# Squaring in halves: moving a change of partitions from the Ln to the squares of the second layer norm

## The chip, the core and the metric

The kernel runs on one core of a Trainium2 chip. A core has TensorE (PE, matrix products; its weight loads are shown apart as PEld), VectorE (DVE), ScalarE (ACT), GpSimd (POOL) and SyncE (SP, which here only issues DMAs). Each engine works through its own list of instructions in order; semaphores tie the lists together. SBUF and PSUM are on-chip memories with 128 partitions; PE writes to PSUM only. The metric is the time of one execution in device microseconds (us). A "run" below is one timed execution.

## The reference, cut to what matters

The input is 32 images of 56 x 56 pixels with 48 channels. Layer 0 is a convolution whose weights depend on the image; layer 1 is a block of shifted window attention followed by a convolutional feed-forward part. The change lies in layer 1, in its second layer norm:

```
x = shortcut + o                    # o: attention output, projected, windows put back
y = _layer_norm(x, ln2_g, ln2_b)    # mean and variance over the 48 channels of a pixel, eps 0.001
y = conv3x3(y, w_ffn1) ...          # feed-forward
def _layer_norm(x, g, b):
    mu = mean(x, axis=-1); var = var(x, axis=-1)
    return (x - mu) * rsqrt(var + EPS) * g + b
```

## The kernel before

Three functions run one behind the other: `layer0` (to about 450 us), `attention` (to about 2260 us) and `feed_forward`. The changed code is in `attention`.

`attention` handles 128 chunks. A chunk is one row of 8 windows of 7 x 7 pixels in two images at once, 392 pixels each. Channels are on partitions: one image has partitions 0 to 47, the other 64 to 111 (`C` = 48, `BO` = 64, `PP` = 112, `T2` = 392). Partitions 48 to 63 are unused and hold zeros.

Work is staggered over chunks by hand. `each_chunk` calls, per engine, a `body(n, ...)` that does the scores, exps and transposes of chunk n, the value products of n and n - 1, the first layer norm of chunk n + 2, and the projection, residual and second layer norm of chunk n - 2. The first four and last four bodies are written out; the rest are two loops of two bodies each. Order within an engine is exactly the order of calls in `body`.

The second layer norm of chunk n - 2 goes like this. Its products are `crossed`: PE reads one image's partitions and writes its result into the other image's; they are issued alternately with the `straight` ones of the first layer norm, which keep the image's partitions.

1. PE, `centers`: the centring matrix times xo, crossed, into bank 1 of `ps_m`. xo itself has its images swapped, as the projection before it was crossed, so the centred values are in the natural order again.
2. ACT, `centered2`: L947 copies them to `xc2`; L950 squares them into `sq2` and raises `squared2`.
3. PE, `variances`: waits for `squared2` (L662, L669 and L670 with `sq`): the sum over channels of sq2, crossed, into the same bank. The sums are thus swapped against `xc2`.
4. ACT, `ln2`: L954 and L955 take Ln(sum/48 + eps), each from one image's partitions of `ps_m` into the other's of `lnv2`, which undoes the swap. `ln2_done` tells PE that the bank is free.
5. ACT, `rsqrt2`: L961 computes exp(-0.5 Ln) into `rstd2`. POOL, `normalize2` (L618), multiplies, ACT applies the affine part (L965), SP stores y.

Neighbours that the prediction speaks of: on ACT the exps of the scores (L932), the copies of the transposed probabilities to `pt` (`transposed`, L939), the copy of attention outputs to `ot` (`outputs`, L924), the keys `ks` (L909), the Ln of the first layer norm (L892). On PE the scores (L683), the transposes of probabilities (L699), the queries of the next chunk with the projection (`queries_and_projection`, L662 with `h`), which wait for `h_done`, `ot_set` and `ln2_done`, and the transposes of v (`value_rows`, L769), which wait for `pt_set` because they write the same PSUM tile `ps_t`. On DVE the masked value rows `vs` (L1122) and the normalized `h` (L1086). On POOL the keys spread over heads (`kex`, L596) and two of the four subtractions of the maximum (L590). In the other stages: L314 of `layer0` (a Gelu from 32 partitions into another 32), and in `feed_forward` L1424 (a copy within partitions 0 to 63 at even steps, within 64 to 127 at odd ones) followed by L1433 (partitions 0 to 47).

Of the kernel before, what the change touches and what calls it, by code (L numbers as in the profile page):

```python
# [23 lines left out]
ACT = mybir.ActivationFunctionType  # L24
AX = mybir.AxisListType

B, H, W, C = 32, 56, 56, 48
# [22 lines left out]
BO = 64  # L50
PP = BO + C
T2 = WS * W
# [353 lines left out]
def attention(nc, x1s, pack, x2s, ys):  # L406
# [7 lines left out]
    with ctx:  # L414
        def sb(name, shape, dtype=F32):
            return ctx.enter_context(nc.sbuf_tensor(name, shape, dtype))

        def sem(name):
            return ctx.enter_context(nc.semaphore(name))
# [4 lines left out]
        bias = sb("bias", [QP, 2, 2, HN])  # L424
# [16 lines left out]
        xc2, sq2, lnv2, rstd2 = sb("xc2", [PP, T2]), sb("sq2", [PP, T2]), sb("lnv2", [PP, T2]), sb("rstd2", [PP, T2])  # L441
# [5 lines left out]
        ps_m = ctx.enter_context(nc.psum_tensor("ps_m", [128, 2, 512], F32))  # L447
# [18 lines left out]
        center2_mm, squared2, var2_mm, ln2_done, rstd2_done, ymul_done, y_set = (  # L466
            sem("center2_mm"), sem("squared2"), sem("var2_mm"), sem("ln2_done"), sem("rstd2_done"),
            sem("ymul_done"), sem("y_set"))
# [4 lines left out]
        def w(name):  # L473
            return PACK2.at(cw, name)
# [5 lines left out]
        def each_chunk(body):  # L480

            split = (RC - 1) * pairs // 2
            last = CHUNKS // 2
            for m in range(EDGE):
                body(2 * m, m, 0, 0)
                body(2 * m + 1, m, 1, 0)
            for low, start, end in ((0, EDGE, split), (1, split, last - EDGE)):
                with body.engine.Fori(start, end) as m:  # L490
                    body(m * 2, m, 0, low)
                    body(m * 2 + 1, m, 1, low)
            for m in range(last - EDGE, last):
                body(2 * m, m, 0, 1)
                body(2 * m + 1, m, 1, 1)

        def has(n, ahead):

            return not isinstance(n, int) or 0 <= n + ahead < CHUNKS

        def by_head(tile):
            return tile[:, :, :].rearrange("q i (h k) -> q (i h) k", h=HEADS)
# [68 lines left out]
        @block.gpsimd  # L571
        def _(pool):
            for a in range(2):
                ins = pool.memset(xin[a][:, :, :], 0.0)
            ins.then_inc(xin_zeroed, 1)
            for a in range(2):
                pool.memset(xres[a][:, :, :], 0.0)
                pool.memset(y[a][:, :, :], 0.0)
            ins = pool.memset(lnv2[:, :], 0.0)
            ins.then_inc(zeroed, 1)  # L580
            pool.wait_ge(weights_in, 16)
            for a in range(2):

                ins = pool.tensor_copy(vs[a][:, :, 2 * HD:VW],
                                       w("couple").unsqueeze(1).to_broadcast([2 * N, 2 * NWC * (HEADS // 2), 2]))
            ins.then_inc(vones_set, 1)

            def shift(n, d):
                pool.wait_ge(max_done, n * DUOS + d + 1)
                pool.tensor_tensor(by_head(s_sb[d]), by_head(s_sb[d]),  # L590
                                   mx[d][:, :, :].rearrange("q i h -> q (i h)").unsqueeze(2).to_broadcast([QP, 2 * HEADS, N]),
                                   ALU.subtract).then_inc(pool_shifted, 1)

            def keys(a, wins):
                for win in wins:
                    ins = pool.tensor_tensor(kex[a][:, win, :, :],  # L596
                                             ks[:, win, :].unsqueeze(1).to_broadcast([PP, HEADS, N]),
                                             w("head").unsqueeze(2).to_broadcast([PP, HEADS, N]), ALU.mult)
                    if win % 2 == 1:
                        ins.then_inc(kex_set, 1)  # L600

            def twice(n):

                pool.wait_ge(v_copied, n + 1)
                pool.nop(nofuse=True)
                pool.tensor_copy(v[:, :, 1, :], v[:, :, 0, :]).then_inc(v_twice, 1)

            def before_keys(n):

                pool.wait_ge(k_set, n + 1)  # L610
                if has(n, -2):
                    pool.wait_ge(s_mm, n * DUOS - DUOS)

            def normalize2(n, m, a):
                pool.wait_ge(rstd2_done, n + 1)
                if has(n, -2):
                    pool.wait_ge(y_out[a], m * 32)
                pool.tensor_tensor(y[a][:, :, 1:1 + W], xc2[:, :].rearrange("c (r n) -> c r n", r=WS),  # L618
                                   rstd2[:, :].rearrange("c (r n) -> c r n", r=WS), ALU.mult).then_inc(ymul_done, 1)

            def body(n, m, a, low):
                if has(n, 1):
                    before_keys(n + 1)
                    keys(1 - a, (0, 1))
                shift(n, 1)
                if has(n, 1):
                    twice(n + 1)
                    keys(1 - a, range(2, 6))
                shift(n, 3)
                if has(n, 1):  # L630
                    keys(1 - a, range(6, NWC))
                if has(n, -2):
                    normalize2(n - 2, m - 1, a)

            twice(0)
            before_keys(0)
            keys(0, range(NWC))
            body.engine = pool
            each_chunk(body)
            last = CHUNKS // 2 - 1  # L640
            normalize2(CHUNKS - 2, last, 0)
            normalize2(CHUNKS - 1, last, 1)
# [231 lines left out]
        def _(act):  # L874
# [68 lines left out]
            def centered2(n):  # L943
                act.wait_ge(center2_mm, n + 1)
                if has(n, -1):
                    act.wait_ge(ymul_done, n)
                act.activation(xc2[:, :], ps_m[0:PP, 1, 0:T2], ACT.Copy)  # L947
                if has(n, -1):
                    act.wait_ge(var2_mm, n)
                act.activation(sq2[:, :], ps_m[0:PP, 1, 0:T2], ACT.Square).then_inc(squared2, 1)  # L950

            def ln2(n):
                act.wait_ge(var2_mm, n + 1)
                act.activation(lnv2[BO:PP, :], ps_m[0:C, 1, 0:T2], ACT.Ln, bias=w("eps")[0:C, :], scale=1 / C)  # L954
                act.activation(lnv2[0:C, :], ps_m[BO:PP, 1, 0:T2], ACT.Ln, bias=w("eps")[BO:PP, :], scale=1 / C).then_inc(ln2_done, 1)  # L955

            def rsqrt2(n):
                act.wait_ge(ln2_done, n + 1)
# [9 lines left out]
            def body(n, m, a, low):  # L968
# [19 lines left out]
                if before2:  # L988
                    centered2(n - 2)
# [8 lines left out]
                if before2:  # L998
                    ln2(n - 2)
                    rsqrt2(n - 2)  # L1000
# [20 lines left out]
            y_affine(n - 3, 1)  # L1021
            transposed(n - 1, 3)
            centered2(n - 2)
            outputs(n - 1)
            ln2(n - 2)
            rsqrt2(n - 2)
            y_affine(n - 2, 0)
            centered2(n - 1)
            ln2(n - 1)
            rsqrt2(n - 1)  # L1030
            y_affine(n - 1, 1)
# [622 lines left out]
```

## Time and profile before

| what | value |
|---|---|
| runs | 3346.29, 3347.68, 3348.07 us; median 3347.68 |
| the profiled execution | 3346.29 us, its span 3344.5 us |
| PE busy | 3142.6 us, 94% of the span |
| PE weight loads | 1982.7 us, 59% |
| DVE busy | 2603.2 us, 78% |
| ACT busy | 2314.4 us, 69% |
| POOL busy | 1914.7 us, 57% |

Busy times are sums over the whole span, of stages with different limits. PE's matmuls overlap, and their ends are modelled. In timeline rows the first number is the start in us from the span's start, the second the duration (of several merged instructions the whole, with xN at the end); then engine, line, operation, written tile <- read tiles, shapes as partitions x elements; in brackets, where given, how long the engine was idle before it and who released it. Starts and durations are rounded to 0.01 us, so a distance may be off by 0.01.

### The profile page before, as it was taken

The page shows a single profiled execution, that of the slowest core. Times are in us where ns is not written, and L with a number is a line of the kernel's source. Part 1 is how long each engine was busy: PE and PEld are TensorE (multiplying, and loading weights), DVE is VectorE, ACT ScalarE, POOL GpSimd, SP SyncE. Part 2 cuts the span into 40 slices and gives each one's busy share as a digit, 9 for nine tenths or more (in the row PEclk, how much of TensorE's full clock was granted, in tenths as well). Part 3 has the DMA queues.
Part 4 walks back from the last instruction along what each step waited for, and adds up shares of the span by engine and source line. Part 5 has one row for each costly group of instructions (what it writes and reads, how often), then busy time and mean ns, then how long its engine had stood idle before and what let it go on. Part 6 is the DMA issues. An engine that isn't in the chain of part 4 may idle for free. (4 is left out here: it accounts for less than half of the span.)

```text
span 3344.5 us, 98870 instructions
## 1 busy us (share of the span) xinstructions
PE 3142.6 (94%) x35124; PEld 1982.7 (59%) x35124; DVE 2603.2 (78%) x4249; ACT 2314.4 (69%) x4196; POOL 1914.7 (57%) x2059
## 2 busy tenths in 40 slices
PE   6988878999999999999999999986999999999998
PEld 2664464666566666666666666653666666666665
DVE  4535535788878888888888888866999999999998
ACT  3414415888888888888888888873666666666665
POOL 1101115777777777777777777753555555555554
PEclk8988887999999999999999999988999999999999
DMA  4412121221121112111211121116665665656563
GB/s 125 116 40 77 58 71 25 49 47 44 44 49 46 44 44 49 45 44 45 48 45 44 45 48 46 44 38 111 100 115 100 108 110 98 117 96 117 94 116 57
DMA packets 235801, 230.41 MB, mean 69 GB/s; under 512 B 118064, under 2 KB 230704, under 8 KB 232624
## 3 DMA queue, kind: packets, MB, share of 16 engines
q1 hardware_dynamic: 235696, 229.19, 34.2%
q8 instruction: 44, 0.72, 0.1%
q14 instruction: 61, 0.50, 0.1%
HBM read 151.32 MB, written 77.76 MB: 68 GB/s over the span
## 5 line engine op out<-in xcount | busy, mean ns | idle before, releaser
L596 POOL TENSOR_TENSOR kex<-ks,cw 112x294 f32<-112x294 f32 x1024 | 741.6, 749 | 286.6 <-ACT ks L909 286.6
L1066 DVE TENSOR_TENSOR s<-ps_s,bias 113x588 f32<-113x588 f32 x512 | 390.6, 763 | 124.8 <-PE ps_s L683 124.6
L1311 POOL TENSOR_TENSOR ya_lo<-ya,ya_hi 128x464 fp32r<-128x464 f32 x224 | 284.2, 1269 | 312.6 <-DVE ya_hi L1481 230.8
L699 PE MATMUL ps_t<-cw,s 113*98 113x113 f32 x3072 | 402.5, 268 | 0.6 <-ACT pt L939 0.6
L1317 POOL TENSOR_TENSOR hid_a_lo<-hid_a,hid_a_hi 128x448 fp32r<-128x448 f32 x224 | 298.8, 1334 | 180.7 <-ACT hid_a_hi L1408 180.7
L1073 DVE TENSOR_REDUCE mx<-s 113x12 f32<-113x588 f32 x512 | 390.5, 763 | 13.3
L699 PEld LDWEIGHTS ps_t<-cw,s 113*98 113x98 f32 x3072 | 290.4, 128 | 185.0 <-issue 180.6
L714 PEld LDWEIGHTS ps_o<-vs,pt 98*49 98x49 f32 x12288 | 305.7, 126 | 148.7 <-issue 141.7
L932 ACT ACTIVATE s<-s 113x588 f32<-113x588 f32 x512 | 345.2, 688 | 50.5 <-POOL s L590 50.5
L683 PE MATMUL ps_s<-kex,q 48*49 48x294 f32 x4096 | 372.4, 421 | 0.0
L939 ACT ACTIVATE pt<-ps_t 98x588 f32<-98x588 f32 x512 | 337.6, 659 | 15.2 <-PE ps_t L699 12.1
L1484 DVE TENSOR_TENSOR yb_sp<-yb,yb_sp 48x464 fp32r<-48x464 f32 x224 | 340.1, 1518 | 7.8
L714 PE MATMUL ps_o<-vs,pt 98*49 98x18 f32 x12288 | 330.4, 199 | 3.0 <-ACT pt L939 1.5
L1354 PE MATMUL ps_b<-ya,cw 128*64 128x448 f32 x1344 | 278.6, 549 | 31.4 <-DMA yb<-y_chunks 31.4
L590 POOL TENSOR_TENSOR s<-s,mx 113x588 f32<-113x588 f32 x256 | 300.0, 1172 | 11.8 <-DVE mx L1073 11.8
L618 POOL TENSOR_TENSOR y<-xc,rstd 112x392 f32<-112x392 f32 x128 | 184.7, 1443 | 185.8 <-ACT rstd L961 185.8
L1415 ACT ACTIVATE hid_b<-ps_b,cw 128x448 f32<-128x448 f32 x112 | 81.2, 725 | 279.8 <-PE ps_b L1356 279.8
L1368 PE MATMUL ps_a<-ya_hi,wa_hi 128*128 128x448 f32 x672 | 261.5, 389 | 0.0
L1368 PE MATMUL ps_a<-ya_hi,wa_lo 128*128 128x448 f32 x672 | 249.8, 372 | 0.0
L1368 PE MATMUL ps_a<-ya_lo,wa_hi 128*128 128x448 f32 x672 | 249.7, 372 | 0.0
L1122 DVE TENSOR_TENSOR vs<-ps_t,cw 98x384 f32<-98x384 f32 x256 | 131.0, 553 | 129.7 <-PE ps_t L769 129.7
L1404 ACT ACTIVATE hid_a<-ps_a,cw 128x448 f32<-128x448 f32 x224 | 162.3, 724 | 100.1 <-PE ps_a L1370 100.1
(174 smaller groups left out, 7353.3 us busy)
## 6 DMA issues: line engine op xcount, KB each, us to landing
ya<-y_chunks SPq DMA_DIRECT2D x64, 532.9 KB, 6.4
y_chunks<-y SPq DMA_DIRECT2D x256, 76.1 KB, 1.9
xin<-x_chunks SPq DMA_DIRECT2D x256, 73.5 KB, 2.6
xres<-x_chunks SPq DMA_DIRECT2D x256, 73.5 KB, 2.0
x_chunks<-xo SPq DMA_DIRECT2D x256, 73.5 KB, 1.8
out<-xr SPq DMA_DIRECT2D x32, 588.0 KB, 5.3
yb<-y_chunks SPq DMA_DIRECT2D x96, 177.6 KB, 8.3
xr<-x_chunks SPq DMA_DIRECT2D x32, 514.5 KB, 5.7
```

Of the source, the lines that this page charges most:

```text
L590: pool.tensor_tensor(by_head(s_sb[d]), by_head(s_sb[d]), mx[d][:, :, :].rearrange("q i h -> q (i h)").unsqueeze(2).to_broadcast([QP, 2 * H ...
L596: ins = pool.tensor_tensor(kex[a][:, win, :, :], ks[:, win, :].unsqueeze(1).to_broadcast([PP, HEADS, N]), w("head").unsqueeze(2).to_broadc ...
L683: mm = pe.matmul(ps_s[BO * u:BO * u + N, img, 0:HN], q[a][group, win, :], kex[a][group, win, :, :].rearrange("c h k -> c (h k)"), start=Tr ...
L699: mm = pe.transpose(ps_t[0:2 * N, i, j * 2 * BO:j * 2 * BO + QP], s_sb[d][:, i, part], w("ident"))
L714: mm = pe.matmul(ps_o[BO * img:BO * img + N, (i * (HEADS // 2) + j) * VW:(i * (HEADS // 2) + j + 1) * VW], pt[win // 2][:, img, j, win % 2 ...
L932: act.activation(s_sb[d][:, :, :], s_sb[d][:, :, :], ACT.Exp).then_inc(exp_done, 1)
L939: act.activation(pt[d][:, :, :, :, :].rearrange("q i j u n -> q i (j u) n"), ps_t[0:2 * N, :, 0:HEADS * BO].rearrange("q i (g n) -> q i g ...
L1066: dve.tensor_tensor(s_sb[d][:, :, :], ps_s[0:QP, :, 0:HN], bias[:, low, int(d == DUOS - 1), :].unsqueeze(1).to_broadcast([QP, 2, HN]), ALU ...
L1073: dve.tensor_reduce(mx[d][:, :, :].rearrange("q i h -> q (i h)"), by_head(s_sb[d]), AX.X, ALU.max).then_inc(max_done, 1)
L1317: pool.tensor_tensor(hid_a_lo[:, T % 4, :], hid_a[:, T % 2, :], hid_a_hi[:, T % 4, :], ALU.subtract).then_inc(a_lo_set, 1)
L1368: pe.matmul(bank[:, 0:T1], weights[:, kw, :], pixels(image[:, :], c, kw), start=kw == 0 and i == 0, stop=False)
L1484: dve.tensor_tensor(yb_sp[BO:PP, px], yb[a][0:C, px], yb_sp[0:C, px], ALU.subtract).then_inc(y_b_set, 1)
```

## The change

The swap of the two images' partitions moves from the Ln to the squares. The square becomes two instructions, each from one image's partitions of `ps_m` into the other's of `sq2`; the variances' product, crossed, then lands in the order of `xc2`, and one Ln over all 112 partitions takes the place of two over 48. As the halves no longer write partitions 48 to 63 of `sq2`, the zeroing at the start is of `sq2` and not of `lnv2`.

```diff
@@ -576,7 +576,7 @@
             for a in range(2):
                 pool.memset(xres[a][:, :, :], 0.0)
                 pool.memset(y[a][:, :, :], 0.0)
-            ins = pool.memset(lnv2[:, :], 0.0)
+            ins = pool.memset(sq2[:, :], 0.0)
             ins.then_inc(zeroed, 1)
@@ -947,12 +947,12 @@
                 act.activation(xc2[:, :], ps_m[0:PP, 1, 0:T2], ACT.Copy)
                 if has(n, -1):
                     act.wait_ge(var2_mm, n)
-                act.activation(sq2[:, :], ps_m[0:PP, 1, 0:T2], ACT.Square).then_inc(squared2, 1)
+                act.activation(sq2[BO:PP, :], ps_m[0:C, 1, 0:T2], ACT.Square)
+                act.activation(sq2[0:C, :], ps_m[BO:PP, 1, 0:T2], ACT.Square).then_inc(squared2, 1)
 
             def ln2(n):
                 act.wait_ge(var2_mm, n + 1)
-                act.activation(lnv2[BO:PP, :], ps_m[0:C, 1, 0:T2], ACT.Ln, bias=w("eps")[0:C, :], scale=1 / C)
-                act.activation(lnv2[0:C, :], ps_m[BO:PP, 1, 0:T2], ACT.Ln, bias=w("eps")[BO:PP, :], scale=1 / C).then_inc(ln2_done, 1)
+                act.activation(lnv2[:, :], ps_m[0:PP, 1, 0:T2], ACT.Ln, bias=w("eps"), scale=1 / C).then_inc(ln2_done, 1)
```

Only ACT's list changes its order. The middle of a body of the main loop, between the copy of xc2 (L947, 112 partitions) and the copy of the outputs to `ot` (L924):

```order
 L939 ACTIVATE pt<-ps_t 98x588
 L947 ACTIVATE xc<-ps_m 112x392
-L950 ACTIVATE sq<-ps_m 112x392
+L950 ACTIVATE sq<-ps_m 48x392
+L951 ACTIVATE sq<-ps_m 48x392
 L924 ACTIVATE ot<-ps_k 112x8x7x7
 L936 REGISTER_ALU
```

One instruction more stands ahead of the `ot` copy. The end of the same body on ACT, between the last two exps (L932) and the wrap of the next input (L880):

```order
 L929 REGISTER_ALU
 L932 ACTIVATE s<-s 113x588 x2
-L954 ACTIVATE lnv<-ps_m,cw 48x392
-L955 ACTIVATE lnv<-ps_m,cw 48x392
+L955 ACTIVATE lnv<-ps_m,cw 112x392
 L961 ACTIVATE rstd<-lnv 112x392
 L880 ACTIVATE xin<-xin 112x7x3
```

One instruction fewer stands ahead of `rstd2` (L961), and what is called L954 before is gone. On PE and DVE the rows are the same as before; on POOL only the tile of one memset differs.

## Rows read from the trace of the kernel before

**Rows 1.** Busy time in a stretch: engine by engine with instruction counts, clock, DMA.

```profile
553.00:2210.00 1657.00, 1603.76 (x27791) 1007.54 (x27789) 1341.54 (x2357) 1460.86 (x2851) 1226.56 (x1488) 1.00 0.19 45
```

**Rows 2.** List of waits: engine line, waited for; us in total, times, longest.

```profile
PEld ps_t L769 <- ACT pt L939: 83.7, 120, 0.7
...
PE ps_m L662 <- ACT lnv L955: 25.4, 91, 0.6
```

**Rows 3.** Timeline of PE: start us, us, line, tiles; a chunk and its neighbours.

```profile
1194.47 0.71 PE L683 MATMUL ps_s<-kex,q 48*49 48x294 f32 x8
...
1210.73 0.51 PE L662 MATMUL ps_m<-h,wqs 48*64 48x392 f32 x1 [0.33 <-ACT lnv L955]
...
1218.65 0.77 PE L699 MATMUL ps_t<-cw,s 113*98 113x113 f32 x6
1219.38 0.51 PE L662 MATMUL ps_m<-sq,cw 48*64 48x392 f32 x1
...
1220.28 0.97 PE L769 MATMUL ps_t<-cw,v 112*98 112x112 f32 x8
1221.19 0.71 PE L683 MATMUL ps_s<-kex,q 48*49 48x294 f32 x8
...
1223.04 0.79 PE L699 MATMUL ps_t<-cw,s 113*98 113x113 f32 x6
...
1929.08 0.71 PE L683 MATMUL ps_s<-kex,q 48*49 48x294 f32 x8
```

**Rows 4.** Timeline of ACT, the same columns, the same chunk.

```profile
1207.92 1.35 ACT L932 ACTIVATE s<-s 113x588 f32<-113x588 f32 x2
1209.30 0.58 ACT L954 ACTIVATE lnv<-ps_m,cw 48x392 f32<-48x392 f32 x1
1209.89 0.58 ACT L955 ACTIVATE lnv<-ps_m,cw 48x392 f32<-48x392 f32 x1
...
1214.03 0.58 ACT L909 ACTIVATE ks<-ps_k,bks 112x392 f32<-112x392 f32 x1
...
1217.26 0.69 ACT L932 ACTIVATE s<-s 113x588 f32<-113x588 f32 x1 [0.36 <-POOL s L590]
...
1218.40 0.49 ACT L947 ACTIVATE xc<-ps_m 112x392 f32<-112x392 f32 x1
1218.78 0.50 ACT L950 ACTIVATE sq<-ps_m 112x392 f32<-112x392 f32 x1
1219.15 0.55 ACT L924 ACTIVATE ot<-ps_k 112x392 f32<-112x392 f32 x1
1219.55 0.68 ACT L939 ACTIVATE pt<-ps_t 98x588 f32<-98x588 f32 x1
1220.29 0.59 ACT L892 ACTIVATE lnv<-ps_m,cw 112x392 f32<-112x392 f32 x1
```

**Rows 5.** Timeline of POOL, after the keys of that chunk.

```profile
1214.77 1.32 POOL L596 TENSOR_TENSOR kex<-ks,cw 112x294 f32<-112x294 f32 x2 [2.16 <-ACT ks L909]
1216.05 1.17 POOL L590 TENSOR_TENSOR s<-s,mx 113x588 f32<-113x588 f32 x1
```

**Rows 6.** Timeline of DVE, normalized rows after the value rows.

```profile
1221.39 1.02 DVE L1122 TENSOR_TENSOR vs<-ps_t,cw 98x384 f32<-98x384 f32 x2 [0.96 <-PE ps_t L769]
...
1223.01 0.60 DVE L1086 TENSOR_TENSOR h<-xc,rstd 112x392 f32<-112x392 f32 x1
```

**Rows 7.** Timeline of ACT in the first and the last stage.

```profile
150.79 2.56 ACT L314 ACTIVATE mid<-pa,cw 32x448 f32<-32x448 f32 x4
...
2805.73 0.58 ACT L1424 ACTIVATE hid_b_sp<-hid_b 64x448 fp32r<-64x448 f32 x1
2806.21 0.66 ACT L1433 ACTIVATE xr<-xr,cw 48x448 f32<-48x448 f32 x1
...
2808.82 0.57 ACT L1424 ACTIVATE hid_b_sp<-hid_b 64x448 fp32r<-64x448 f32 x1
2809.43 0.67 ACT L1433 ACTIVATE xr<-xr,cw 48x448 f32<-48x448 f32 x1
```

## The prediction

> **What bounds the kernel now.** I read the table of stretches first. From 553 to 2210 us, the attention stage, PE is busy 1603.76 of 1657.00 us at a granted clock of 1.00, ACT 1460.86, DVE 1341.54 and POOL 1226.56 [rows 1]. Only this stage holds the changed code; what lies around it is the same work. PE looks like the bound, but its busy time is of overlapped matmuls, so the question is what it waits for. The list of waits gives one wait of weight inside the stage: the matmuls at L662 (queries and projection) wait for the Ln at L955 91 times, 25.4 us in total; the transposes at L769 have their weight load held by the pt copy of L939 120 times [rows 2].
>
> The second point makes me distrust "PE bound", so I walked through one chunk, first on PE and then on ACT. The period: the scores of L683 start at 1194.47, 1221.19 (two bodies later) and 1929.08 [rows 3]. That is 26.72/2 = 13.36 us a body, and 734.61 us for 55 bodies, again 13.36.
>
> In the body, follow what releases what. At 1210.73 PE starts the queries, 0.33 us idle, released by L955, which ended at 1210.47 [rows 3, 4]. Keys follow; their ACT copy L909 releases POOL at 1214.77 after 2.16 us idle [rows 5]; POOL then works without a gap, and its subtraction L590 releases ACT at 1217.26 after 0.36 us idle [rows 4]. From 1217.26 ACT does not rest: exp, pt copy (L939), xc2 copy (L947), squares (L950), ot copy (L924), pt copy (L939). Each ends as PE needs it: the squares end at 1218.78 + 0.50 = 1219.28 and PE's variances start at 1219.38; the pt copy ends at 1219.55 + 0.68 = 1220.23 and PE's value rows (L769) start at 1220.28 [rows 3, 4]. The distances, 0.10 and 0.05 us, are the length of a hand-over. So this stretch of ACT stands on the loop too, without any idle time of PE telling of it.
>
> Without the wait at 1210.73 this loop would last: queries 1210.73 to value rows 1220.28, 9.55; value rows to the transposes of L699 at 1223.04, 2.76; from transposes to the next group at PE's own pace 0.73, as L699 at 1218.65 to L662 at 1219.38. Sum 13.04 us. The wait at the queries therefore costs 13.36 - 13.04 = 0.32 us a body, and the loop through ACT has no more slack than that.
>
> **What the change adds.** The squares of L950 (112 partitions, one instruction) become two of 48 partitions, each from one half of PSUM into the other half of SBUF. Does half the partitions mean half the time? No: the Ln of 48 partitions (L954) took 0.58 us and the Ln of 112 partitions (L892) 0.59 [rows 4]. I take 0.50 us for each half square, as L950.
>
> The start-to-start distances matter more than the durations. L947 to L950 is 1218.40 to 1218.78, 0.38, though L947 takes 0.49; L950 to L924 is 0.37, though it takes 0.50 [rows 4]. Neighbours on ACT overlap by 0.11 to 0.13 us. But L954 to L955 is 1209.30 to 1209.89, 0.59 for a 0.58 us instruction, and the exp pair that began at 1207.92 and took 1.35 ends at 1209.27, 0.03 before L954 [rows 4]: no overlap on either side. What these have in common with the new squares is that the partitions at which they read or write differ from their neighbour's. Two rows outside the stage separate this from the function and the size. L1424 writes partitions 0 to 63 at even steps and 64 to 127 at odd ones, and L1433 after it works from partition 0. After the even one (2805.73 + 0.58 = 2806.31) L1433 starts at 2806.21, overlapping by 0.10; after the odd one (2808.82 + 0.57 = 2809.39) it starts at 2809.43, with a gap of 0.04 [rows 7]. And the four L314, which cross partitions, took 2.56 us together, 0.64 each [rows 7].
>
> **A rule against this.** The Trainium skill (ScalarE: Activation LUTs, What ACT_TABLE_LOAD costs) states that back-to-back ACTIVATEs overlap by about 93 ns. The rows agree for neighbours on the same partitions and not for the pairs just named. By that rule the added instruction would cost about 0.4 us; that is a rival below, with its own numbers from rows.
>
> So before: L947 to L924 0.75 us (1218.40 to 1219.15). After: 0.49 + 0.03 + 0.50 + 0.01 + 0.50 + 0.03 = 1.56, with gaps of 0.03 where the exp met L954 and 0.01 where L954 met L955. The insertion is 0.81 us. The wait on var2_mm stays where it is. Queued behind it are L924 and L939, both 0.81 later. PE's variances come (0.49 + 0.03 + 0.50 + 0.01 + 0.50) - (0.38 + 0.50) = 0.65 later; PE needs 0.90 from variances to value rows in either case, so these would be 0.65 late by PE and are 0.81 late by the pt copy: 0.81 counts.
>
> **What the change removes.** L954 and L955 become one Ln. From the end of the exps (1209.27) to the end of L955 (1210.47) are 1.20 us; after, the full Ln of 0.59 overlaps its neighbour by some 0.10, as L950 does: 0.49. The Ln is done 0.71 earlier against the exps. But the exps themselves stand against PE's later value rows, and the wait at the queries was only 0.32. What is late next there? PE's own order (13.04 above), and h. L1086 on DVE ends at 1223.01 + 0.60 = 1223.61 [rows 6], 3.33 us after the value rows at 1220.28 on which its chain hangs, while PE's own pace gives 2.76 + 0.73 = 3.49. The hand-over at a group that waits took 0.10 (squares to variances) to 0.26 (L955 at 1210.47 to 1210.73), so h gives 3.43 to 3.59. I take 3.53, nearer the middle: 0.04 over PE's pace. The bounds are 0 and 0.10. L618 on POOL and L961 only come earlier relative to the queries.
>
> The memset of POOL changes its tile and not its size (112x392): nothing.
>
> **The sum.** New loop: 13.04 + 0.81 + 0.04 = 13.89. Against 13.36 that is +0.53 us a body. Chunks 0 to 125 pass the squares inside a body, and the last two bodies lack the neighbouring chunks' work that makes the loop tight, so 124 bodies: +66 us. The two drained chunks add 0.65 and give back about the same: 0. The profiled execution took 3346.29 us, 1.8 more than its span of 3344.5, and it is the fastest of the three runs; their median is 3347.68, 1.4 more. So 3346.3 + 66 = 3412 for an execution like the profiled one, and 3413 for the median of runs, which I forecast. One hundredth of a microsecond in the loop is 1.2 us of this. The likeliest case's own range: h free and one of the three boundaries still overlapping (0.81 - 0.13 = 0.68, loop 13.72, +45) gives 3392; h at its upper bound gives 13.95, +73, 3421.
>
> **The rivals.**
> 1. *The half squares overlap like their neighbours.* For: L947, L950, L924 all do, and the function stays Square or Copy. Against: L954, L955, L314 and the odd L1424. Then the insertion is 0.38, the loop 13.04 + 0.38 + 0.04 = 13.46, +0.10 a body, 12 us: 3360 (3355 with h free, 3367 with h at its bound). 14%. (By the Trainium skill's page ScalarE: Activation LUTs, section What ACT_TABLE_LOAD costs, this is the case to expect; the rows bear it out only where the partitions stay the same.)
> 2. *Faster: the insertion disappears and the removed wait stays won.* The mechanism is the Ln at the queries: it is the only wait on which PE is seen idle. It decides if the two squares together lengthen ACT's stretch by under 0.32 us, for instance if each cost half, so that nothing is added: loop 13.04 (13.08 with h), -0.28 to -0.32, 35 to 40 us less: 3310. For: the seen wait is there. Against: the 0.58 and 0.59 of the two sizes of Ln, and the constant 0.10 and 0.05 of the hand-overs. 5%.
> 3. *The two cancel.* Some partial overlap and a late h, with an insertion near the 0.32 of the wait: within 7 us of before. 5%.
>
> **How the numbers follow.** Likeliest case 76%. A change of 0.2%, 6.7 us, is what a measurement can tell here. Faster: rival 2, 5%. The same: rival 3 and the low end of rival 1, 7%. Slower: the rest, 88%. The range has to reach down into rival 1, whose centre is 3360, to leave out no more than 2 in 10 with safety: 3358 to 3424, its upper end from the bound 3421 and a little for the tail.
>
> **What would show it.** The timeline of ACT: L950 and L951 near 0.50 us each, with starts 0.51 apart (rival 1: 0.38); L951 to L924 0.53. The distance L947 to L924: 1.56 (rival 1: 1.13). Scores to scores 13.89. PE then idles before the variances, about 0.65 us, and again before L769, 0.16, both put down to ACT; the wait on the Ln is gone from the list, and h of L1086 takes its place with a few hundredths. ACT's busy time stays about as it was. The prediction is wrong if PE keeps starting the variances 0.73 us after the transposes: then that stretch had slack. It would be too low if PE's new idle time cost it its granted clock of 1.00.

## The result and the profile after

The changed kernel takes 3405.01 us (median of three, 3398.68 to 3407.35), against 3347.68 before: 1.0169 times as long, with a 95% interval of 1.0145 to 1.0192. Its profiled execution took 3408.9 us with a span of 3407.0. The busy times of the page and the stretch of attention answer to those shown of before ([rows 1] for the second):

```profile
PE 3144.9 (92%) x35124; PEld 1981.8 (58%) x35124; DVE 2619.1 (77%) x4249; ACT 2320.6 (68%) x4196; POOL 1860.1 (55%) x2059
...
553.00:2210.00 1657.00, 1547.77 (x26873) 970.01 (x26872) 1312.86 (x2280) 1417.14 (x2755) 1132.57 (x1437) 1.00 0.18 44
```

ACT has as much to do as before and yet shows less in this stretch, 1417.14 us for 1460.86. The loop has become longer and fewer bodies fit: 1460.86 us over 1657/13.36 bodies is 11.78 us each, 1417.14 over 1657/13.83 is 11.83. PE is the same at 12.93 and 12.92. The granted clock is still 1.00. So nothing costs more work to speak of; something stands in the way of the next thing.

PE's timeline of one body after the change, with the scores of the next one and of the one behind it:

```profile
1214.05 0.78 PE L699 MATMUL ps_t<-cw,s 113*98 113x113 f32 x6
1215.40 0.51 PE L662 MATMUL ps_m<-sq,cw 48*64 48x392 f32 x1 [0.57 <-issue]
...
1216.44 0.98 PE L769 MATMUL ps_t<-cw,v 112*98 112x112 f32 x8
1217.34 0.71 PE L683 MATMUL ps_s<-kex,q 48*49 48x294 f32 x8
...
1231.17 0.71 PE L683 MATMUL ps_s<-kex,q 48*49 48x294 f32 x8
...
1244.99 0.71 PE L683 MATMUL ps_s<-kex,q 48*49 48x294 f32 x8
```

Scores to scores is 13.83 us in both bodies, for 13.36 in [rows 3]. Transposes to variances is 1.35 us where it was 0.73, and variances to value rows 1.04 where it was 0.90. ACT and its two neighbours in the same body:

```profile
1213.80 0.49 ACT L947 ACTIVATE xc<-ps_m 112x392 f32<-112x392 f32 x1
1214.30 0.49 ACT L950 ACTIVATE sq<-ps_m 48x392 f32<-48x392 f32 x1
1214.81 0.49 ACT L951 ACTIVATE sq<-ps_m 48x392 f32<-48x392 f32 x1
1215.32 0.53 ACT L924 ACTIVATE ot<-ps_k 112x392 f32<-112x392 f32 x1
1215.74 0.64 ACT L939 ACTIVATE pt<-ps_t 98x588 f32<-98x588 f32 x1
...
1218.54 0.57 ACT L955 ACTIVATE lnv<-ps_m,cw 112x392 f32<-112x392 f32 x1
1219.13 0.53 ACT L961 ACTIVATE rstd<-lnv 112x392 f32<-112x392 f32 x1
...
1220.43 0.95 DVE L1079 TENSOR_TENSOR s<-s,mx 113x588 f32<-113x588 f32 x1
...
1219.74 1.01 POOL L618 TENSOR_TENSOR y<-xc,rstd 112x392 f32<-112x392 f32 x1 [1.14 <-ACT rstd L961]
```

L947 to L924 is 1.52 us for 0.75 in [rows 4]. The two squares take 0.49 each at half the partitions, and start 0.51 apart, so neither half nor overlap helps. The hand-overs that gave ACT's part in the loop away are there again: the squares end at 1215.30 and the variances start at 1215.40 (0.10); the pt copy ends at 1216.38 and the value rows start at 1216.44 (0.06).

The waits of the whole span:

```profile
POOL kex L596 <- ACT ks L909: 419.0, 127, 10.9
...
PEld ps_t L769 <- ACT pt L939: 99.6, 120, 0.8
PE ps_m L662 <- issue: 92.2, 248, 1.1
...
ACT pt L939 <- PE ps_t L699: 52.5, 137, 3.8
```

The wait on the Ln of L955 [rows 2] is gone, as it should be. The new idle of 0.57 us a body before the variances is not put down to ACT but to "issue", 92.2 us in 248 times where before had 21.0 in 124: who reads only for names of engines misses PE's largest new idle.

Set out as a ledger of one body, in medians of even and odd bodies, the loop has three legs: scores to the xc2 copy (L947), that copy to the ot copy (L924), and from there to the next scores. "First subtraction" is DVE's of the first group (L1079 in before), to which the experiments lead.

```
                         loop   to L947   L947-L924   to scores   first subtraction
before                  13.36    10.57       0.75        2.03       0.77
after                   13.83    10.28       1.52        2.02       0.96 / 1.05
difference              +0.47    -0.28      +0.77       -0.01
```

The first leg is 0.28 us shorter and the middle one 0.77 longer. Over 124 bodies the difference is 58 us; from the scores of chunk 2 to those of chunk 125, 123 bodies, the traces show 1642.6 us before (553.6 to 2196.2) and 1700.0 after (554.2 to 2254.2), 57.4 more. The start adds 0.6 us and what follows 4.5 (1148.3 to 1152.8). Of these 4.5 only 0.3 are in `feed_forward`, whose code is the same (from its first product at L1354 to the end 1056.4 us before and 1056.7 after); 0.5 are in the last two bodies and 3.8 between the last scores and that product, where the last chunks drain. There PE's granted clock fell from 1.00 (2.4 GHz) to 0.50 (1.2 GHz) 7.1 us after the last scores, and in before 16.4 us after them; in the 21.8 us from the last scores it was 0.66 in the mean and 0.88 in before, and ACT waited there up to 1.9 us for PE's transposes, for 0.7 in before. In the traces of the twelve further kernels it fell 14.6 to 18.6 us after the last scores, so the early fall stands in this one trace, and why it came early is open.

### The profile page after: what moved, and what is told of

It reads as the page before. It is cut to its first block and busy times, and to the rows that moved or that the text cites. A ratio compares the mean times of both kernels' runs of the same rounds, so it can differ in the third digit from the quotient of the medians.

```text
span 3407.0 us, 98870 instructions
## 1 busy us (share of the span) xinstructions
PE 3144.9 (92%) x35124; PEld 1981.8 (58%) x35124; DVE 2619.1 (77%) x4249; ACT 2320.6 (68%) x4196; POOL 1860.1 (55%) x2059
## 5 line engine op out<-in xcount | busy, mean ns | idle before, releaser
L1073 DVE TENSOR_REDUCE mx<-s 113x12 f32<-113x588 f32 x512 | 391.1, 764 | 13.3
L932 ACT ACTIVATE s<-s 113x588 f32<-113x588 f32 x512 | 338.7, 685 | 48.6 <-POOL s L590 48.5
L590 POOL TENSOR_TENSOR s<-s,mx 113x588 f32<-113x588 f32 x256 | 299.6, 1170 | 16.2 <-DVE mx L1073 16.2
L1354 PE MATMUL ps_b<-ya,cw 128*64 128x448 f32 x1344 | 278.9, 549 | 31.2 <-DMA yb<-y_chunks 31.2
L1079 DVE TENSOR_TENSOR s<-s,mx 113x588 f32<-113x588 f32 x256 | 228.9, 894 | 8.8
```

What stands on the lines that cost most here:

```text
L590: pool.tensor_tensor(by_head(s_sb[d]), by_head(s_sb[d]), mx[d][:, :, :].rearrange("q i h -> q (i h)").unsqueeze(2).to_broadcast([QP, 2 * H ...
L932: act.activation(s_sb[d][:, :, :], s_sb[d][:, :, :], ACT.Exp).then_inc(exp_done, 1)
L1073: dve.tensor_reduce(mx[d][:, :, :].rearrange("q i h -> q (i h)"), by_head(s_sb[d]), AX.X, ALU.max).then_inc(max_done, 1)
L1354: mm = pe.matmul(bank, by_column[:, tap, HA:HID], pixels(ya[a][:, :], c, tap), start=tap == 0, stop=False)
```

## The experiments

### The removal alone

One Ln, one square, no swap; what remains is the removal:

```diff
-act.activation(lnv2[BO:PP, :], ps_m[0:C, 1, 0:T2], ACT.Ln, bias=w("eps")[0:C, :], scale=1 / C)
-act.activation(lnv2[0:C, :], ps_m[BO:PP, 1, 0:T2], ACT.Ln, bias=w("eps")[BO:PP, :], scale=1 / C).then_inc(ln2_done, 1)
+act.activation(lnv2[:, :], ps_m[0:PP, 1, 0:T2], ACT.Ln, bias=w("eps"), scale=1 / C).then_inc(ln2_done, 1)
```

> One full square in its old place and one full Ln, nothing swapped back, so the variances of the two images are exchanged in the output. It is the removal by itself. Theory A (the stretch of ACT ahead of the value rows sets the loop, and the one Ln frees PE's start of the queries): the loop falls from 13.36 to 13.04 to 13.08 us a body, 124 bodies, 35 to 40 us less, 3308 to 3313 us. Rival (the second Ln was hidden, PE's wait is only booked there): 13.3 and more, 3340 to 3348 us.

Measured: 3326.11 us (3324.37 to 3328.06), 0.9939 of before [0.9918, 0.996]. Loop 13.22, by turns 13.16 and 13.29. The sign is as expected, the size is not: 0.13 us of the 0.28 to 0.32. Neither the 13.04 to 13.08 of the expectation nor the 13.3 of its rival came. The timeline shows what is late now:

```profile
1204.73 1.02 POOL L618 TENSOR_TENSOR y<-xc,rstd 112x392 f32<-112x392 f32 x1 [0.65 <-ACT rstd L960]
...
1205.22 1.16 DVE L1078 TENSOR_TENSOR s<-s,mx 113x588 f32<-113x588 f32 x1
...
1206.42 0.69 ACT L932 ACTIVATE s<-s 113x588 f32<-113x588 f32 x1 [0.17 <-DVE s L1078]
```

DVE's subtraction takes 1.16 us (1.08 in the other body) in place of 0.77, and ACT's exp waits for it. With the Ln done earlier, POOL's product L618 now starts 0.49 us ahead of the subtraction; in the body of before it started behind it and was itself the longer one (1.50 us). The subtraction ends 0.63 us after L618 does (1205.75, 1206.38), as if it had begun its work only then.

### Three ways to add a square

All three have the single Ln and differ in what is inserted. A second full square into a spare tile:

```diff
+act.activation(spare[:, :], ps_m[0:PP, 1, 0:T2], ACT.Square)
 act.activation(sq2[:, :], ps_m[0:PP, 1, 0:T2], ACT.Square).then_inc(squared2, 1)
```

> As the kernel with the Ln alone, but with a second full square of 112 partitions ahead of the first, into a spare tile: the same count of ACT instructions as the changed kernel, all on the same partitions. Variances exchanged as there. Theory A (an overlap with the neighbour is lost only where the first partition read or written differs): squares 0.38 us apart, loop 13.42 to 13.46, 3355 to 3362 us. Rival B (any second square of the same PSUM bank follows without overlap): L947 to L924 1.52 us, loop 13.83, about 3405 us.

Two squares of 48 partitions, both at partitions 0 to 47:

```diff
-act.activation(sq2[:, :], ps_m[0:PP, 1, 0:T2], ACT.Square).then_inc(squared2, 1)
+act.activation(spare[0:C, :], ps_m[0:C, 1, 0:T2], ACT.Square)
+act.activation(sq2[0:C, :], ps_m[0:C, 1, 0:T2], ACT.Square).then_inc(squared2, 1)
```

> Two squares of 48 partitions, both from and to partitions 0 to 47, the first into a spare tile; the upper image is left out of the squares, and the variances are exchanged. Theory A: the first partition stays 0 throughout, so they overlap, 0.38 us apart, loop 13.42 to 13.46, 3355 to 3362 us. Rival C (instructions on fewer partitions than their neighbour do not overlap): as the changed kernel, 0.50 us apart, loop 13.83, about 3405 us. Rival B as C.

The two halves, each straight onto its own partitions:

```diff
-act.activation(sq2[:, :], ps_m[0:PP, 1, 0:T2], ACT.Square).then_inc(squared2, 1)
+act.activation(sq2[0:C, :], ps_m[0:C, 1, 0:T2], ACT.Square)
+act.activation(sq2[BO:PP, :], ps_m[BO:PP, 1, 0:T2], ACT.Square).then_inc(squared2, 1)
```

> Two squares of 48 partitions, partitions 0 to 47 into 0 to 47 and 64 to 111 into 64 to 111, one full Ln; variances exchanged. No instruction reads one half and writes the other, but the first partition changes from instruction to instruction. Theory A in its form 'a change of the first partition is enough': L947 to L950 overlaps (both begin at 0), so 0.38, L950 to L951 0.50, L951 to L924 0.51: L947 to L924 1.39, loop 13.70, 3389 us. Rival D (it is crossing from one half to the other within an instruction that stops the overlap): 1.13 us, loop 13.44, 3357 us. Rival B or C: 1.52 us, 13.83, 3405 us.

Measured: 3367.67, 3370.67 and 3376.69 us, one execution each, beside 3347.97 for before; loops 13.55, 13.53 and 13.69. The third time is some 9 us short for its loop: chunk 0 to chunk 2 took 28.3 us in that execution and 37.2 to 38.6 in before, after and the two beside it, as the granted clock rose to 1.00 at 529.9 us and not at 549 to 557. So I compare the loops. ACT's timeline of the two squares at partition 0:

```profile
1205.04 0.49 ACT L948 ACTIVATE xc<-ps_m 112x392 f32<-112x392 f32 x1
1205.41 0.48 ACT L951 ACTIVATE spare<-ps_m 48x392 f32<-48x392 f32 x1
1205.79 0.48 ACT L952 ACTIVATE sq<-ps_m 48x392 f32<-48x392 f32 x1
1206.17 0.52 ACT L925 ACTIVATE ot<-ps_k 112x392 f32<-112x392 f32 x1
```

and of the straight halves:

```profile
1211.85 0.49 ACT L947 ACTIVATE xc<-ps_m 112x392 f32<-112x392 f32 x1
1212.23 0.48 ACT L950 ACTIVATE sq<-ps_m 48x392 f32<-48x392 f32 x1
1212.72 0.49 ACT L951 ACTIVATE sq<-ps_m 48x392 f32<-48x392 f32 x1
1213.24 0.53 ACT L924 ACTIVATE ot<-ps_k 112x392 f32<-112x392 f32 x1
```

Read the distances of the starts. At the same first partition they are 0.37, 0.38, 0.38, whether the neighbour has 48 partitions or 112 (the kernel with the spare full square shows 0.38 three times too). Between the halves the distance is 0.49, and from the upper half back to the ot copy 0.52, while the first half, which starts where its neighbour did, still overlaps (0.38). No instruction here crosses partitions within itself. What costs the overlap is therefore the step from one first partition to another between neighbours. The added square costs 0.38, 0.38 and 0.64 us from L947 to L924, and 0.77 in the changed kernel, which has three such steps for two.

The loop of the third, 13.69, is the 13.70 expected. The first two kept their overlap as expected, but their loops came out 0.1 above the 13.42 to 13.46. The loops do not grow by as much as the middle leg over the removal alone: 0.33, 0.31 and 0.47, and 0.61 for the changed kernel. The ledger shows where the rest is:

```
                         loop   to L947   L947-L924   first subtraction
removal alone           13.22    10.43       0.76        1.08 / 1.16
+ full square           13.55    10.38       1.13        1.10 / 1.19
+ two at partition 0    13.53    10.40       1.13        1.11 / 1.19
straight halves         13.69    10.28       1.39        0.96 / 1.05
after                   13.83    10.28       1.52        0.96 / 1.05
```

As the insertion grows, the first leg shrinks by up to 0.15 us: POOL's L618 hangs on ACT's chain and starts 2.56 and 2.71 us after the scores in the removal alone, 2.40 and 2.49 in the changed kernel, and is so out of DVE's way sooner. The first leg is no longer there than without any meeting (10.32, next section). That the earlier L618 is the whole reason is argued, not shown.

### The meeting of DVE and POOL, taken away

The removal alone, with the exp into `rstd2`, on which L618 waits, moved behind the first pt copy of the next body:

```diff
 if before:
     transposed(n - 1, 2)
+if has(n, -3):
+    rsqrt2(n - 3)
...
 if before2:
     ln2(n - 2)
-    rsqrt2(n - 2)
```

> The kernel with the Ln alone, but the exp that gives rstd2 (and with it the start of POOL's product y, L618) stands after the first pt copy of the next body. Variances exchanged as there. In the kernel with the Ln alone the loop was 13.22 us where 13.08 had been expected; L618 then started 0.4 to 0.5 us before DVE's first subtraction and that subtraction took 1.1 to 1.2 us where it took 0.77 before. Theory E (POOL's product, when it is first, holds DVE up; the late subtraction holds the exp, the next pt copy and the keys): L618 now starts after the subtraction, which takes 0.77 us again, loop 13.09, 3308 to 3314 us. Rival F (the loop is 13.22 for another reason, the hand-over of h or PE's own order): loop stays 13.20 to 13.25, 3326 us or a little more.

Measured: 3314.78 us (3312.64 to 3320.96), 0.99 of before [0.9856, 0.9944]. Loop 13.11.

```profile
1199.85 0.77 DVE L1080 TENSOR_TENSOR s<-s,mx 113x588 f32<-113x588 f32 x1
...
1200.57 1.02 POOL L618 TENSOR_TENSOR y<-xc,rstd 112x392 f32<-112x392 f32 x1 [1.85 <-ACT rstd L960]
```

The subtraction is back at 0.77, the product at 1.02, and the first leg at 10.32. The loop lost the wait on the Ln (0.25 us a body against before) once the meeting was out of it. So the gain that the removal alone lacked had gone to this meeting; that moving the exp also changed ACT's order at the end of the body is a part that this run does not separate. The alternating bodies of the swap by halves, further below, do: their order is the same, and only who starts first differs.

### The squares alone, both Ln kept

The straight halves put into the kernel of before, whose two Ln go on doing the swap; the output is that of before:

```diff
-act.activation(sq2[:, :], ps_m[0:PP, 1, 0:T2], ACT.Square).then_inc(squared2, 1)
+act.activation(sq2[0:C, :], ps_m[0:C, 1, 0:T2], ACT.Square)
+act.activation(sq2[BO:PP, :], ps_m[BO:PP, 1, 0:T2], ACT.Square).then_inc(squared2, 1)
```

> The kernel before with its square in two halves, 0 to 47 into 0 to 47 and 64 to 111 into 64 to 111; the two Ln stay. It is the addition by itself, output unchanged. Against the run with such squares and one Ln (13.69 us) it has only the second Ln more. Theory A with E (with the longer ACT stretch the exps and the Ln are no longer POOL's but follow the pt copy, so the second Ln comes to PE only 0.0 to 0.2 us late, and a later L618 spares DVE): loop 13.76, about 3398 us. Rival (the two terms of the sum are independent of each other, 13.36 + 0.64): loop 14.00, 3427 us.

Measured: 3402.64 us beside 3348.76, one execution. Loop 13.80 for 13.76 expected, nearly that of the changed kernel. The independent sum (before plus 0.64) would have been 14.00 and is refuted. PE's wait on the Ln is gone from the list of waits although both Ln are still there, and the first leg is 10.39 for 10.57. The variances start 1.04 us ahead of the value rows, for 0.90 in before, so the first layer norm's Ln and with it the exps and the two Ln come earlier against the scores: the last Ln ends 2.49 us after them, for 2.64 and 2.71. The insertion thus covers by itself most of the wait that the change was to remove.

The same halves with one Ln gave 13.69. So the second Ln is worth 0.11 us once the squares are split, and without the split 0.13 as it stands (13.36 against 13.22) and 0.25 with the meeting taken away (13.11).

### Work moved out of the loop: the affine behind keys and values

ACT's y affine (L965) stands between the second pt copy and the keys on which POOL waits. It is moved behind keys and values, in before and in after:

```diff
-if has(n, -3):
-    y_affine(n - 3, 1 - a)
 if after:
     keys(n + 1)
     value_columns(n + 1)
+if has(n, -3):
+    y_affine(n - 3, 1 - a)
```

> The kernel before with one move: ACT's affine part of y (L965, 0.71 us, 0.61 from start to start) stands after the keys and values instead of before them, in the 1.0 us in which ACT waits for PE's centring. Output unchanged. Theory A (the loop runs through ACT's pt copy, keys, POOL's kex, exp, pt, squares): keys and all that follows 0.61 us earlier against PE; PE's own order with the hand-over of h and the two Ln is next: loop 13.1 (13.0 to 13.2), 3315 to 3325 us. Rival (PE is the bound and its one wait for the Ln the only loss): the Ln keeps its distance, loop 13.3 to 13.4, 3340 to 3350 us.

> The changed kernel with the same move of L965. Output unchanged. Theory A (its loop of 13.83 is ACT's stretch in full): loop 13.83 - 0.6 = 13.23, 3331 us. Rival (PE's new idle time before the variances is booked to ACT, but the loop is elsewhere): 13.7 to 13.83, 3390 to 3405 us.

Measured: before with the move 3336.34 us (3322.89 to 3345.69), 0.996 [0.994, 0.9981], loop 13.26; after with the move 3363.74 (one execution), loop 13.51. Each gained, 0.10 and 0.32 us a body, less than the 0.26 and 0.60 expected and more than their rivals had it. In after the keys' copy starts at 5.54 to 5.62 us in the body instead of 5.92; PE's keys end at about 5.5, so it cannot come earlier. The rows of before with the move show more:

```profile
1199.37 0.59 ACT L909 ACTIVATE ks<-ps_k,bks 112x392 f32<-112x392 f32 x1 [0.16 <-PE ps_k L662]
...
1203.70 1.26 DVE L1079 TENSOR_TENSOR s<-s,mx 113x588 f32<-113x588 f32 x1
...
1206.52 1.18 POOL L590 TENSOR_TENSOR s<-s,mx 113x588 f32<-113x588 f32 x1 [0.38 <-DVE mx L1073]
```

The keys' copy now waits for PE (0.16). DVE's other subtraction meets POOL's `kex`, whose row starts at 1203.01, and takes 1.26 us; POOL's next subtraction then waits for DVE 0.38 us. In after with the move that subtraction takes 1.27 us and more in every body, in before with the move only in every other one. Again an engine that came earlier ran into another.

### A swap elsewhere: the exp into rstd2

The swap can also be done by the exp that follows the Ln, in two crossing halves, with a full square and a full Ln; the output is that of before:

```diff
-act.activation(rstd2[:, :], lnv2[:, :], ACT.Exp, scale=-0.5).then_inc(rstd2_done, 1)
+act.activation(rstd2[BO:PP, :], lnv2[0:C, :], ACT.Exp, scale=-0.5)
+act.activation(rstd2[0:C, :], lnv2[BO:PP, :], ACT.Exp, scale=-0.5).then_inc(rstd2_done, 1)
```

> The swap put into the exp instead of the squares: one full square, one full Ln, and the exp into rstd2 in two halves that cross. Output unchanged. Theory A with E: ACT's stretch to the value rows is as in the kernel before (insertion 0), PE's queries are free as with the Ln alone, POOL's product starts after DVE's subtraction (which stays at 0.77 us), but the two halves hold the next pt copy up by 0.5 us and with it PE's transposes and the keys by 0.1: loop 13.20 to 13.25, 3328 to 3335 us. Rival (any second instruction of a swap costs its 0.6 to 0.8 us wherever it stands): 13.36 or more, 3347 us or more.

and the same with the affine moved as above:

> As the kernel with the exp in halves, and L965 after the keys and values. Output unchanged. What the runs with the late L965 showed (the keys then wait for PE's own products and gain 0.3 to 0.4, and DVE's and POOL's instructions fall on each other anew): loop 13.1 to 13.2 by the sum, 3318 to 3328 us. Rival (the new meeting of DVE and POOL that held the kernel with the late L965 at 13.26 returns here): 13.2 to 13.3, 3328 to 3340 us.

Measured: 3358.19 us (3344.62 to 3371.6), 1.0027 [1.0008, 1.0045], loop 13.41; with the affine moved 3344.22 (3333.64 to 3356.4), 0.9989 [0.9974, 1.0003], loop 13.35. Both are slower than expected. The first stands where its rival had it (13.36 or more), the second above both of its numbers. The bodies alternate, 13.68 and 13.14 (13.76 and 12.94 with the move). One body and the next of the first kernel, scores, DVE and POOL:

```profile
1197.53 0.71 PE L683 MATMUL ps_s<-kex,q 48*49 48x294 f32 x8
...
1200.63 1.02 POOL L618 TENSOR_TENSOR y<-xc,rstd 112x392 f32<-112x392 f32 x1 [1.10 <-ACT rstd L961]
...
1200.67 1.61 DVE L1079 TENSOR_TENSOR s<-s,mx 113x588 f32<-113x588 f32 x1
...
1211.22 0.71 PE L683 MATMUL ps_s<-kex,q 48*49 48x294 f32 x8
...
1214.41 0.77 DVE L1079 TENSOR_TENSOR s<-s,mx 113x588 f32<-113x588 f32 x1
...
1214.46 1.61 POOL L618 TENSOR_TENSOR y<-xc,rstd 112x392 f32<-112x392 f32 x1 [1.18 <-ACT rstd L961]
...
1224.35 0.71 PE L683 MATMUL ps_s<-kex,q 48*49 48x294 f32 x8
```

In the first body POOL starts 0.04 us ahead: it runs at its 1.02, and DVE takes 1.61. In the second DVE starts 0.05 ahead: it runs at its 0.77, and POOL takes 1.61. The first body lasts 13.69 us and the second 13.13, because the loop waits for DVE's subtraction and not for POOL's product. The second body has the same two half exps as the first, so they are not by themselves what makes this kernel slow, as the rival had it. A few hundredths of a microsecond in the start decide over half a microsecond.

### The exp's halves apart

Here the second half of that exp leaves the end of the body and stands behind the first pt copy of the next, so that L618 can't be ahead of the subtraction; the output is again that of before:

```diff
-act.activation(rstd2[:, :], lnv2[:, :], ACT.Exp, scale=-0.5).then_inc(rstd2_done, 1)
+act.activation(rstd2[BO:PP, :], lnv2[0:C, :], ACT.Exp, scale=-0.5)
...
+def rsqrt2_rest(n):
+    act.activation(rstd2[0:C, :], lnv2[BO:PP, :], ACT.Exp, scale=-0.5).then_inc(rstd2_done, 1)
...
+if has(n, -3):
+    rsqrt2_rest(n - 3)
 if after:
     queries(n + 1, 1 - a)
```

> The kernel with the exp in halves, but the second half stands after the first pt copy of the next body, so that POOL's product can't start before about 3.9 us after the scores. Output unchanged. In the kernel with both halves together every other body had POOL's product start 0.03 us before DVE's subtraction; the subtraction then took 1.61 us and the body 13.68, while the bodies in which the product came 0.05 us after it took 13.14. Theory E (it is who comes first): the subtraction takes 0.77 us in every body, loop 13.11 as in the kernel with the later exp, 3314 to 3320 us. Rival G (the half exps themselves cost it, by their place on ACT): 13.3 to 13.4, 3340 to 3358 us.

and with the affine moved as well:

> The same with L965 after the keys and values. Output unchanged. If ACT's stretch still set the loop, up to 0.3 us more: 12.9 to 13.0, 3290 to 3303 us (PE's own order with the hand-over of h is then the bound). If DVE and POOL meet anew, as they did in the other kernels with the late L965 (a subtraction of 1.27 us on DVE): 13.1 to 13.3, 3316 to 3340 us. The second is the likelier.

Measured: 3344.74 us (3335.53 to 3351.63), 0.9985 [0.9973, 0.9997], loop 13.34; with the move 3324.97 (3321.9 to 3334.78), 0.9939 [0.9923, 0.9956], loop 13.19. The first as ACT and DVE had it:

```profile
1208.68 0.66 ACT L939 ACTIVATE pt<-ps_t 98x588 f32<-98x588 f32 x1
1209.36 0.53 ACT L963 ACTIVATE rstd<-lnv 48x392 f32<-48x392 f32 x1
1209.91 0.59 ACT L902 ACTIVATE q<-ps_m,bqs 112x392 f32<-112x392 f32 x1
...
1209.19 0.77 DVE L1086 TENSOR_TENSOR s<-s,mx 113x588 f32<-113x588 f32 x1
```

The subtraction is at 0.77 in every body. But the half exp at another first partition has lost the overlap on both of its sides: from the pt copy to the queries' copy are 1.23 us here, where the full exp in the same place took 0.98 in the kernel with the later exp (1199.33 to 1200.31). Those 0.25 us stand in the loop (13.34 for 13.11), and the half exp has so undone the gain: the rival, 13.3 to 13.4, came and not the 13.11. With the affine moved the loop falls to 13.19, within the 13.1 to 13.3 held likelier, and that kernel, which computes what before computes, is the fastest of those here that do: 0.6% below before. Its list of waits in attention has POOL's L590 waiting for DVE's maxima 50.0 us in 124 bodies, which is what it would meet next.

## Why the prediction was right, and where not

It forecast 3413 us, 3392 to 3421 for its own case, and the kernel took 3405.01. By its steps:

- **The loop.** That ACT's middle stretch stands on the loop, read from the constant hand-overs of 0.10 and 0.05 us, held: they are 0.10 and 0.06 after the insertion, and 0.77 us of insertion appear as 0.77 in the ledger.
- **The cost of a half square.** 0.50 expected, 0.49 measured; half the partitions save nothing.
- **The lost overlap.** The distance L947 to L924 was forecast as 1.56 and is 1.52. The starts of the squares are 0.51 apart as forecast, L951 to L924 0.51 for 0.53: the gaps of 0.03 were 0.01 to 0.02. The condition it named, that the partitions differ from the neighbour's, was right: the straight halves lose the overlap without any crossing inside an instruction.
- **The variances** came 0.62 later for 0.65; the value rows 0.04 less late than the 0.81, as the insertion was smaller, with the last pt copy at 0.64 to 0.65 us where it had been 0.68.
- **The wait removed.** Without it the first leg was to be 13.89 - 1.56 - 2.03 = 10.30, and it is 10.28. But this was right in the changed kernel only. As a price of the removal by itself, 0.28 to 0.32, it failed: the removal alone gained 0.13. The step that failed is "L618 and L961 only come earlier": L618 came ahead of DVE's subtraction and made it 0.31 and 0.39 us longer. In the changed kernel the meeting adds 0.19 and 0.28 to the subtraction, and the first leg shows none of it. Nor was the wait the removal's alone: with the split squares and both Ln it is gone too, and 0.18 of the 0.28 with it. The prediction reasoned about neither, so that its first leg is right to 0.02 us is in part luck.
- **h at the queries.** 0.04 us was taken over PE's pace of 0.73; transposes to queries are 0.77 and 0.71 by turns, so about 0.01. The list of waits was to name h there with a few hundredths of a microsecond a body, and has it only 3.4 us in 2 times.
- **What the profile would show.** The idle before the variances was to be put down to ACT, and the page puts it to "issue" (0.57 us a body); before the value rows, where 0.16 was forecast, PE itself shows only 4.2 us in 25 times, and its weight load 99.6 us for 83.7 in before, 0.13 more a body.
- **The sum.** +0.53 a body was forecast and +0.47 measured: 0.04 of it in L947 to L924, 0.02 in the first leg and 0.01 behind the ot copy. That is 8 us over 124 bodies, as much as the distance from 3413 to the median 3405. In the profiled execution the last chunks gave 4.5 us back: 3412 was forecast for one like it and it took 3408.9. The prediction had put the drained chunks at 0; PE's earlier fall to half its clock stands in those 4.5.

The rival of overlapping half squares (13.46) is refuted by the starts. The rival of a faster kernel rested on the one seen wait, and would have needed halves at half the time. The rival that the two cancel needed an insertion near 0.32.

## What to carry to other kernels

Before an instruction is split by partitions, read the starts of its neighbours and not its duration: here a half cost all of 0.49 us, and the overlap with both neighbours besides. Look for the engine in the loop by hand-overs that never vary, since the engine that is always just in time leaves no idle to be listed. And when an instruction comes earlier, look at what another engine does at that moment.

## What the runs showed of the hardware

- **Overlap of ACT's neighbours hangs on the first partition.** 0.37 to 0.38 us from start to start for instructions of 0.48 to 0.51 us at the same first partition, with 48 or 112 partitions; 0.49 to 0.52 where the first partition changes. The Trainium skill (ScalarE: Activation LUTs, What ACT_TABLE_LOAD costs) has back-to-back ACTIVATEs overlap by about 93 ns; the first kind agrees, with 0.10 to 0.13 us, and for the second kind the measurement decides: no overlap. In the straight halves the first partition read and the one written changed together. In the changed kernel L947 and L950 differ only in the one written (0.50 apart) and L951 and L924 only in the one read (0.51), and both pairs lost the overlap, so either one seems to be enough. But L950 and L951 also cross, and no run has one of the two changed without a crossing.
- **DVE and POOL take turns whole.** When POOL's product started first, DVE's subtraction ended 0.62 to 0.63 us after it, in the removal alone as in the swap by halves (1201.65 and 1202.28); when DVE started first, POOL ended 0.89 after it (1215.18 and 1216.07). Alone they take 0.77 and 1.02, so all but 0.13 to 0.15 us of the second stands behind the end of the first. The Trainium skill (SBUF — State Buffer, SBUF: two separate sides) calls the port pair that DVE and GpSimd share an exclusive lock, held for the whole instruction by the one that starts first, when a DVE operation has two SBUF inputs and the GpSimd one reads SBUF; both are so here, and the trace agrees to within those 0.13 to 0.15 us.
- **A hair in the start flips the loop.** 0.04 us decided who went first, and with it 13.69 or 13.13 us for the body. A loop can settle into alternating bodies for this alone, so its mean must be taken over pairs.
